# A new order for TensorE's attention loop, with scratch, scatters and a gather moved

## The diff under test

In the attention loop an iteration now runs: next scores, the values of two iterations back, queries (from iteration 1 or 2 on), then memory reads, logits or transposes; the logits move from iterations 4 to 7 to 12 to 15, and VectorE's copies follow that order. The scratch `sil`, `sdn0` and the rows of `hA` are placed elsewhere, and the first SiLU waits for the third block's stores in place of the fourth's. The 32 scatters are issued four per chunk over eight chunks. The second down piece `sdn1` is fetched after four results of the down half. In the routed stage `gather_x` and `add_rows` are issued behind all eight up pieces of the next tile.

```diff
--- before.py
+++ after.py
@@ -90,10 +90,9 @@
     for G in range(NB * NP):
         b, i = G // NP, G % NP
         before.append(n)
-        names = [("am", G, 0)]
+        names = [("am", G, 0), ("am", G, 1)]
         if b >= 1 and 10 <= i <= 13:
             names.append(("lg", 4 * (b - 1) + i - 10))
-        names.append(("am", G, 1))
         if b >= 1 and 1 <= i <= 8:
             names.append(("tr", 4 * (b - 1) + (i - 1) // 2, (i - 1) % 2))
         for nm in names:
@@ -212,8 +211,8 @@
     sgu = Region(nc, R1).sb("sgu_sb", [P, 2 * GUW], BF16)
     hA = Region(nc, R1 + 49152).sb("hA", [P, 21 * S], BF16)
     hB = Region(nc, RB).sb("hB", [P, S], BF16)
+    sdn0 = Region(nc, RB + 10240).sb("sdn0", [P, SC * 512], BF16)
     sd0 = Region(nc, RB + 4096)
-    sdn0 = sd0.sb("sdn0", [P, SC * 512], BF16)
     sil = sd0.sb("sil", [P, 2 * 512], BF16)
     rt = Region(nc, sd0.off)
     rt2i = Region(nc, R1 + 49152 + 21 * 4096)
@@ -231,7 +230,7 @@
 
     cmpj = Region(nc, sd0.off).sb("cmpj", [P, NJ * 8], F32)
     texp = rt.sb("texp", [P, NJ], F32)
-    assert rt.off <= RB + 32768, rt.off - RB
+    assert rt.off <= RB + 10240, rt.off - RB
     rt2 = Region(nc, rt2i.off)
     rc = rt2.sb("rc", [P, 256], F32)
     widx = rt2.sb("widx", [P, NJ * NPC], U32)
@@ -289,7 +288,9 @@
         return ps[:, :].bitcast(BF16).rearrange("p (k s) -> p k s", k=8)
 
     def hsh(c, lo, hi):
-        return hA[:, S * c + lo:S * c + hi] if c < 21 else hB[:, lo:hi]
+
+        i = c + 2 if c < 19 else c - 19
+        return hA[:, S * i + lo:S * i + hi] if c < 21 else hB[:, lo:hi]
 
     def piece(c):
 
@@ -503,7 +504,8 @@
                 g.wait_ge(s_io, 7)
                 g.wait_ge(s_rt, 1)
                 g.wait_ge(s_tini, 16)
-                for t in range(NT):
+            if 6 <= c < 14:
+                for t in (2 * (c - 6), 2 * (c - 6) + 1):
                     for k in range(2):
                         g.indirect_dma_start(
                             out=tab_r, out_offset=bass.IndirectOffsetOnAxis(
@@ -516,7 +518,8 @@
                 g.wait_ge(s_x2e, 16)
                 g.dma_start(sdn0[:, :], sdn_d[0]).then_inc(s_sdn[0], 16)
         assert done == UNITS
-        g.wait_ge(s_u, len(SEQ))
+
+        g.wait_ge(s_o, 4)
         g.dma_start(sdn1[:, :], sdn_d[1]).then_inc(s_sdn[1], 16)
         for i in range(4):
             g.wait_ge(s_cv[i], 16 * (UNITS // 4))
@@ -586,14 +589,15 @@
                 if j + 1 < NJ:
                     load_piece(j + 1, 2 * q)
                     load_piece(j + 1, 2 * q + 1)
-                if j >= 2 and q == 0:
-                    add_rows(j - 2)
-                if q == 1 and j + 2 < NJ:
-                    gather_x(j + 2)
             if j == 0:
 
                 for i in range(4):
                     g.wait_ge(s_ost[i], 16 * NT)
+
+            if j + 2 < NJ:
+                gather_x(j + 2)
+            if j >= 2:
+                add_rows(j - 2)
             for dc in range(4):
                 load_piece(j, 8 + dc)
         add_rows(NJ - 2)
@@ -735,33 +739,37 @@
                     t.wait_ge(s_tev, 2 * NT)
                     t.wait_ge(s_msc, 32)
                 scores(G, tc)
+                if it >= 2 and tc != 2:
+                    weighted(it - 2)
                 if G < KC - 4:
 
-                    if tc < 8:
-                        queries(G + 4, 2 * tc, 2 * tc + 2)
-                    elif tc >= 9:
-                        queries(qi, (0, 3, 6, 8, 10, 12, 14)[tc - 9], (3, 6, 8, 10, 12, 14, 16)[tc - 9])
-                elif qi < NB * KC:
-                    queries(qi, tc, tc + 1)
-                if tc < 4:
-                    memory_part(G, 0, tc)
-                elif tc < 8:
-                    if b >= 1 and 10 <= n <= 13:
-                        T = 4 * (b - 1) + n - 10
-                        if tc == 4:
-                            t.wait_ge(s_jev, JP[("lg", T)])
-                        ins = router_part(T, 0, True, range(4 * (tc - 4), 4 * (tc - 3)))
-                        if tc == 7:
-                            ins.then_inc(s_j, 1)
-                elif tc < 12:
+                    if 1 <= tc < 9:
+                        queries(G + 4, 2 * tc - 2, 2 * tc)
+                    elif tc >= 10:
+                        queries(qi, (0, 3, 6, 9, 12, 14)[tc - 10], (3, 6, 9, 12, 14, 16)[tc - 10])
+                elif qi < NB * KC and tc >= 1:
+
+                    queries(qi, tc if tc > 1 else 0, tc + 1)
+                if 1 <= tc < 5:
+                    memory_part(G, 0, tc - 1)
+                elif 8 <= tc < 12:
                     memory_part(G, 1, tc - 8)
+                elif b >= 1 and 10 <= n <= 13 and tc >= 12:
+                    T = 4 * (b - 1) + n - 10
+                    if tc == 12:
+                        t.wait_ge(s_jev, JP[("lg", T)])
+                    ins = router_part(T, 0, True, range(4 * (tc - 12), 4 * (tc - 11)))
+                    if tc == 15:
+                        ins.then_inc(s_j, 1)
                 elif b >= 1 and 1 <= n <= 8 and tc == 13:
                     T, h = 4 * (b - 1) + (n - 1) // 2, (n - 1) % 2
                     t.wait_ge(s_ln, NT + T + 1)
                     t.wait_ge(s_jev, JP[("tr", T, h)])
                     transposes(NT + T, h, psJ).then_inc(s_j, 1)
-                if it >= 1:
-                    weighted(it - 1)
+                if it >= 2 and tc == 2:
+
+                    weighted(it - 2)
+        weighted(NB * NP * NT - 2)
         weighted(NB * NP * NT - 1)
 
 
@@ -965,7 +973,7 @@
                     s.wait_ge(s_pv, it - 2)
                 own.mark(s.activation(pb[:, 1024 * (it % 3):1024 * (it % 3 + 1)],
                                       psS[:, 1024 * (it % 2):1024 * (it % 2 + 1)], AF.Exp, scale=SCALE), s_ex)
-                if tc == (12 if G < KC - 4 else 8) and G + 4 < NB * KC:
+                if tc == (13 if G < KC - 4 else 8) and G + 4 < NB * KC:
                     sigma_exp(G + 4)
                 if tc == 10 and b >= 1 and n in (0, 2, 4, 6):
                     inv_std(NT + 4 * (b - 1) + n // 2)
@@ -981,8 +989,7 @@
                                   psS[:, 512 * (k % 2):512 * (k % 2 + 1)], AF.Silu, bias=gb[:, c:c + 1]), s_sil)
 
 
-        s.wait_ge(s_x2[3], 48)
-        s.wait_ge(s_x2e, 16)
+        s.wait_ge(s_x2[2], 64)
         for k in range(len(SEQ)):
             shared_silu(k)
             if k == 7:
@@ -1168,13 +1175,13 @@
             T = 4 * (b - 1) + n // 2
             if b >= 1 and n in (0, 2, 4, 6):
                 stats(NT + T, block_buf(b - 1, n // 2))
+            if G + 4 < NB * KC:
+                sigma(G + 4)
+            remembered(G, 1)
             if b >= 1 and 10 <= n <= 13:
                 Tl = 4 * (b - 1) + n - 10
                 v.wait_ge(s_j, JP[("lg", Tl)] + 1)
                 own.mark(v.tensor_copy(lgt[:, 8 * Tl:8 * (Tl + 1)], psJ[:, 0:8]), s_jev)
-            if G + 4 < NB * KC:
-                sigma(G + 4)
-            remembered(G, 1)
             if b >= 1 and n in (0, 2, 4, 6):
                 normalise(NT + T, block_buf(b - 1, n // 2))
             if b >= 1 and 1 <= n <= 8:
```

## What the kernel has to compute

```python
h = layernorm(x)
q, k, v = h @ Wq.T, h @ Wk.T, h @ Wv.T
probs = softmax(einsum('bsqhd,bthd->bqhst', qh, kh) * 0.125)
a_dot = einsum('bqhst,bthd->bsqhd', probs, vh)
sigma_q = elu(q)
a_mem = sigma_q @ memory / (sigma_q @ memory_norm)
x = x + a_dot * (1.0 - w) + a_mem * w          # w = sigmoid(memory_weight)
h = layernorm(x)
logits = h @ router_w.T                        # top 2 of 8, weights renormalised
moe = sum_e combine[:, e] * ((silu(h @ gw[e]) * (h @ uw[e])) @ dw[e])
shared = (silu(h @ s_gate_w + b) * (h @ s_up_w + b)) @ s_down_w + b
x = x + moe + shared
```

## Baseline

| | |
|---|---|
| median of 3 runs | 3672.64 us (3665.13 to 3993.04) |
| the profiled execution | 3674.92 us, span 3673.4 us on the slowest core |
| spans of the 8 cores | 3607.1 to 3673.4 us |
| TensorE busy | 3351.5 us (91%) |
| ScalarE busy | 1291.5 us (35%) |
| VectorE busy | 931.3 us (25%) |
| GpSimd busy | 671.0 us (18%) |

### Profiler output for the unedited kernel

One profiled execution on the slowest core, in us unless ns is written; L12 is line 12 of the kernel. 1 busy time (PEld: TensorE's weight loads), 2 busy tenths in 40 slices (PEclk: granted clock), 3 DMA queues, 4 the chain that ended last, 5 costly groups with the idle time before them and its releaser, 6 DMA issues.

```text
span 3673.4 us, 65615 instructions; the slowest of 8 cores (3607.1 to 3673.4 us)
## 1 busy us (share of the span) xinstructions
PE 3351.5 (91%) x25043; PEld 1785.3 (49%) x25043; DVE 931.3 (25%) x2146; ACT 1291.5 (35%) x1528; POOL 671.0 (18%) x732
## 2 busy tenths in 40 slices
PE   4989999889888777979999999989999999999998
PEld 2445544444444443434444444446555565565564
DVE  4323334334424423201011022211111111111111
ACT  2258898889889885101010000001111011110011
POOL 0000000000000000030000000024444444444443
PEclk9999999999999998989999999999999999999999
DMA  8866677877876745676999665453654755656722
GB/s 207 148 136 128 149 136 143 143 138 135 144 133 129 125 80 132 98 93 106 130 128 125 111 177 160 136 189 83 204 169 128 227 132 162 193 157 185 241 53 47
DMA packets 130716, 517.90 MB, mean 141 GB/s; under 512 B 64624, under 2 KB 65136, under 8 KB 96880
## 3 DMA queue, kind: packets, MB, share of 16 engines
q0 software_dynamic: 92544, 386.18, 53.3%
q1 hardware_dynamic: 37872, 127.52, 11.8%
HBM read 1152.52 MB, written 230.24 MB: 376 GB/s over the span
## 4 chain that ended last, share of the span: by engine, by line
PE 72%; DMA 11%; ACT 7%; issue 5%; DVE 4%; POOL 0%; DVEq 0%; ACTq 0%; SPq 0%; POOLq 0%
PE psS L882 18%; PE psS L782 16%; PE psV L862 8%; PE psV L826 8%; ACT pb L966 7%; PE psQ L662 6%; PE psV L696 6%; PE psS L679 6%; DMA wd<-ew_b,widx 5%; DMA xb<-x 2%; DMA wqr<-wq_b 1%; PE psJ L713 1%; DMA sgu_sb<-sgu 1%; DVE qT L1086 1%; DVE stat L1038 1%
## 5 line engine op out<-in xcount | busy, mean ns | idle before, releaser
L966 ACT ACTIVATE pb<-psS 128x1024 bf16<-128x1024 f32 x1024 | 1022.0, 1023 | 155.1 <-PE psS L679 128.9
L782 PE MATMUL psS<-xlnT,sgu_sb 128*128 128x512 bf16 x2816 | 622.4, 383 | 48.8 <-issue 23.2
L696 PE MATMUL psV<-va,pb 128*128 128x65 bf16 x8192 | 432.3, 194 | 83.8 <-ACT pb L966 62.0
L696 PEld LDWEIGHTS psV<-va,pb 128*128 128x128 bf16 x8192 | 349.2, 98 | 291.2 <-issue 234.1
L999 ACT ACTIVATE sl<-psS 128x352 bf16<-128x352 f32 x156 | 72.4, 464 | 1176.5 <-PE psS L882 818.4
L782 PEld LDWEIGHTS psS<-xlnT,sgu_sb 128*128 128x128 bf16 x2816 | 277.1, 99 | 391.8 <-issue 68.3
L882 PE MATMUL psS<-wd,xgT 128*128 128x352 bf16 x2496 | 392.2, 319 | 36.4 <-DMA wd<-ew_b,widx 31.4
L679 PE MATMUL psS<-qT,kT 64*128 64x512 bf16 x2048 | 408.4, 394 | 14.8 <-issue 14.7
L882 PE MATMUL psS<-wc,xgT 128*128 128x352 bf16 x1872 | 378.7, 313 | 3.3 <-DMA wc<-ew_b,widx 1.6
L662 PE MATMUL psQ<-xlnT,wqr 128*128 128x512 bf16 x960 | 340.6, 389 | 21.2 <-DVE qT L1086 18.6
L534 POOL DMA_INDIRECT wd<-ew_b,widx x273 | 270.1, 989 | 411.5 <-PE psS L882 235.4
(11 more groups left out here) (146 smaller groups left out, 2369.0 us busy)
## 6 DMA issues: line engine op xcount, KB each, us to landing
ew_b<-ew POOLq DMA_DIRECT2D x96, 1408.0 KB, 16.0
xb<-x SPq DMA_DIRECT2D x32, 1024.0 KB, 16.8
wqr<-wq_b SPq DMA_DIRECT2D x64, 512.0 KB, 5.4
sgu_sb<-sgu POOLq DMA_DIRECT2D x22, 1024.0 KB, 15.9
x_r<-xb SPq DMA_DIRECT2D x16, 1024.0 KB, 8.6
x2s<-x_r SPq DMA_DIRECT2D x64, 256.0 KB, 3.9
out<-osb SPq DMA_DIRECT2D x64, 256.0 KB, 2.7
sdn<-sdn POOLq DMA_DIRECT2D x4, 2816.0 KB, 19.8
```

The lines of the kernel that those rows point to most:

```text
L696: ins = t.matmul(psV[:, 512 * hd + 65 * qs:512 * hd + 65 * (qs + 1)], pb[:, 1024 * (it % 3) + 512 * hd + P * qs: 1024 * (it % 3) + 512 * h ...
L782: ins = t.matmul(ps, sgu[:, o:o + P], xln((tb + 1) % 4, kc, 0, 512), start=(kc == 0), stop=(kc == KC - 1))
L966: own.mark(s.activation(pb[:, 1024 * (it % 3):1024 * (it % 3 + 1)], psS[:, 1024 * (it % 2):1024 * (it % 2 + 1)], AF.Exp, scale=SCALE), s_ex)
```

## On the chip

Faster: a run takes 4.3% less time than it did.

| | before | after |
|---|---|---|
| median of the runs beside each other | 3712.07 us (4 runs) | 3765.47 us (4 runs) |
| undisturbed runs | 3665.13 and 3672.64 us | 3500.36 and 3521.67 us (two further runs) |
| ratio of the undisturbed runs | 1 | 0.957, 95% interval 0.9438 to 0.9701 |

In many executions of this program, whichever kernel runs, cores 0 to 3 or 4 to 7 show a lower granted clock (0.955 on cores 0 to 3 of the profiled execution after, 0.983 on the others); the medians hold such executions and the ratio leaves them out. A ratio of 0.957 is 158 us less than 3669 us. The rows of after are those of core 7 (span 3507.7 us, clock 0.981), which was also the core of the rows before (3673.4 us).

The account below looks back on a forecast made before the run. The prediction took ScalarE's exponential, 1024 of 1023 ns, as the attention loop's floor and counted idle time before it. Its terms summed to 3673 - 60 - 9 - 15 = 3589 us, likeliest 3590, range 3540 to 3645.

Parts of the forecast that it names:

- Faster by over 2%: Whole kernel: the outcome given chance 0.56, against 0.40 for within 2% and 0.04 for slower.
- The term of 60 us: Attention loop after the first twelve groups: two thirds of ScalarE's remaining 93 us of idle time won, 60 us.
- a part of 12.2 us: Attention loop: TensorE's wait for the router's logits, which now come last; part of it counted within the 60 us.
- That the first twelve groups gain nothing: Attention's first twelve groups, about 220 us: TensorE busy 88.67 of 92 us, so about 36 us of ScalarE's idle time stays.
- The seam: Change to the shared expert: first SiLU starts before the last row stores, its product still follows four normalisations; 9 us gained.
- The scatters: 1561 to 1653 us, 32 scatters in a row: about 30 us of TensorE's work lost, spreading returns 15.
- The routed stage: Routed experts: weights, 31.4 us of waits, land earlier but the gather of x later; nothing counted.
- The path to a slower kernel: TensorE's instruction stream paces attention, late gather of x doubles waits at expert changes, scatters' loss only moves: about 3704 us, chance 0.04.

## Looking back

### Why the prediction was right in direction and too small

It forecast 3590 us (3540 to 3645), 83 us less than before; the undisturbed runs took 3500 and 3522 us, below that range, and the ratio 0.957 (0.9438 to 0.9701) is 158 us less. Faster by over 2% was right. The main cause of the outcome is the attention loop: put into the old kernel alone, it brought attention's 64 groups from 1189 to 1089 us, as far as the full change did (1088).

**The size of the loop's gain, the step that failed.** The prediction took ScalarE's exponential for a floor of 1023 ns an iteration and counted only its idle time, 60 us of it to be won. Idle time fell by 69 us on core 7 (155.1 to 85.9); in size that part was nearly right. Not foreseen was that 1024 exponentials of 1023 ns need not take 1022 us: when the scores lie ready before an exponential ends, the next starts before that end, and the median distance of two starts (cores 4 to 7) falls from 1053 to 921 ns in groups 16 to 47 and from 1128 to 904 ns in groups 48 to 63. With that, their busy time fell from 1022.0 to 985.1 us. The term of 60 us measured 100. The trace before could have told: in it two exponentials at 1000.57 us took 1.94 us together, so the second started 0.92 us after the first. The Trainium skill, "ScalarE: Activation LUTs", section "What ACT_TABLE_LOAD costs", says that activations back to back overlap by about 93 ns. The trace agrees in kind: the 716 overlapping pairs on that core overlap by 107 ns in the mean, the 357 before by 72.

**What does it.** The prediction gave nearly all of the gain to the lag (values taken two iterations back in place of one), and to the waits for VectorE only a part of 12.2 us. Taken apart, the lag alone brought 46 us, the order alone (queries from a later iteration, logits last) 50, both 87, and the place right behind the scores at most 13 more. They work on different things. With the lag alone the exponentials' busy time on core 7 fell from 1022.0 to 989.6 us and the idle time only from 155.1 to 132.7; with the order alone busy time stayed, at 1019.7, and idle time fell to 87.5. In groups 12 to 47 the lag took 88.4 us of it to 83.3, the order to 38.7. So the idle time that a scores matmul ended was mostly no wait for values, and that its 60 us came out near 69 is luck: the lag that was to bring them brought 22. A part is shown to be TensorE standing before the queries' and the logits' banks until VectorE had emptied them, with the scores behind it late: with the order alone the mean distance to the next exponential fell at iteration 0 from 1448 to 999 ns, and at iteration 4, in the groups with logits, from 2207 to 1033. These two are 24 of the order's 36 us in groups 16 to 47; the rest of the order's gain is not placed. The list of waits puts such a wait under the queries and logits, ScalarE's row puts its consequence under the scores, and there it is larger: TensorE's mean waits were 0.35 and 0.96 us, the distances shrank by 0.45 and 1.17.

**That the first twelve groups gain nothing** was wrong by 10 us: 236.3 to 226.3 us (the prediction took them for about 220 us long). Of ScalarE's idle time there, said to stay at 36 us, 37.5 became 24.9 on core 7. TensorE, 88.67 of 92 us busy in a window there, could do more; in the same window it then did 1009 matmuls in place of 928.

**The seam** to the shared expert, forecast 9 us for a SiLU that no longer waits for the last stores: 10.5 us (54.7 to 44.2), and the wait of 12.6 us became one of 2.9 for VectorE's product, as the prediction had it.

**The scatters**, taken for 30 us lost of which spreading returns 15: spread alone, they brought about 19 (ratio 0.9947, 0.991 to 0.9984). The sum is near, the split is not: on core 7 all 31 us of the stall came back (168.8 to 138.1 us), by the median of the cores 16, and 7 are lost again in the chunks behind; what is left of the 19 beyond these 9 is not placed. The forecast read one core: only one half of the cores has the stall, the other half at most a wait of 7.6 us for weights that GpSimd fetches behind the scatters. Why TensorE stands still on that half is open.

**The routed stage**, counted as nothing: 1245.5 and 1249.0 us, and 1252.9 with the gather and the adds put back. On core 7 the waits for weights (31.4 us) became waits for x (35.2). The path to a slower kernel, in which the wait at each change of expert would double, did not come: at tiles 6, 11, 15, 20, 25, 29 and 33 the one wait replaces the other.

The down half gained 9 us, which the prediction did not have; the fetch of its second piece starts later there, and TensorE's wait for VectorE's sums fell from 8.3 to 2.0 us. It was not tried alone. The stages of the traces add up to about 128 us and the ratio to 158 with a wide interval. The undisturbed runs' cores have a median span of 3482 and 3494 us, where the four of the trace have 3505, so 10 to 22 us lie between executions. Another 10 to 20 lie in the slowest core, which was 36 us above the median core in the trace before, 16 and 26 in the undisturbed runs after.

### What to carry to other kernels

An engine's mean time for an instruction is no floor for a stream of them: look for a stretch in which its queue was full, divide that stretch by the count, and take this. When one engine paces a loop, the operands of its next instruction should be ready before its present one ends; let consumers lag one more buffer, and keep whatever may wait for a third engine off the steps in front of the producer. Idle time that ends at a producer is not always caused by it: ask what the producer's engine stood before.

### What was not expected of the hardware

- An exponential of 128x1024 took 1024 to 1026 ns after a wait (core 7), yet starts came 904 ns apart when the scores were ready (median), and the instruction itself then showed up to 1118 ns (95th percentile, groups 48 to 63). Before the change 357 pairs overlapped on core 7, by 72 ns in the mean, after it 716, by 107 ns.
- From the middle of 32 indirect scatters in a row (0.97 us each on GpSimd, one every 1.24 us) to 8 us behind the last, TensorE on core 7 ran single matmuls, mostly 1.5 to 3.6 us apart, with no releaser on record for the gaps; the mean granted clock of that window was 0.83. In five executions this was so on one half of the cores only. Spread four to a chunk, the same scatters left TensorE busy for 92.00 of 92 us.
